# Attention, first score pass: three mask products of a head pair as one product of 384 columns

### What does this kernel compute?

```python
attn = jnp.einsum('bqhd,bkhd->bhqk', q_blhd, k_blhd) / jnp.sqrt(jnp.asarray(HD, dtype=x_bld.dtype))
mask = (jnp.arange(l)[None, :] <= jnp.arange(l)[:, None])[None, None]
neg_inf = jnp.finfo(attn.dtype).min
attn = jax.nn.softmax(jnp.where(mask, attn, neg_inf), axis=-1)
y_blhd = jnp.einsum('bhqk,bkhd->bqhd', attn, v_blhd)
```

### What does the change do?

The two early score products now follow the first late one directly. One mask product with the mask tile repeated three times covers columns 128 to 511 of bank 0, in place of three mask products of 128 columns. The second late product and its mask come last, as before.

```diff
-                    for k in range(2):
-                        h, wide = 2 * p + k, 512 * k
-                        near = 256 + 128 * k
-
-                        if k == 1:
-                            nc.tensor.matmul(psS[:, near:near + P], Q[:, par, h, 0:P], lat[:, par, 0, 0:P],
-                                             start=False, stop=False)
-                            nc.tensor.matmul(psS[:, near:near + P], S.identb[:], mask_s[:], start=False, stop=True)
-                        nc.tensor.matmul(psS[:, wide:wide + SEQ], Q[:, par, h, P:SEQ], lat[:, par, 0, :],
-                                         start=True, stop=False)
-                        last = nc.tensor.matmul(psS[:, wide + P:wide + SEQ], S.identb[:], mask_s[:],
-                                                start=False, stop=(k == 1))
-                        if k == 0:
-                            nc.tensor.matmul(psS[:, near:near + P], Q[:, par, h, 0:P], lat[:, par, 0, 0:P],
-                                             start=False, stop=False)
-                            nc.tensor.matmul(psS[:, near:near + P], S.identb[:], mask_s[:], start=False, stop=False)
+                    late = [Q[:, par, 2 * p + k, P:SEQ] for k in range(2)]
+                    early = [Q[:, par, 2 * p + k, 0:P] for k in range(2)]
+                    nc.tensor.matmul(psS[:, 0:SEQ], late[0], lat[:, par, 0, :], start=True, stop=False)
+                    nc.tensor.matmul(psS[:, SEQ:SEQ + P], early[0], lat[:, par, 0, 0:P], start=False, stop=False)
+                    nc.tensor.matmul(psS[:, SEQ + P:512], early[1], lat[:, par, 0, 0:P], start=False, stop=False)
+                    nc.tensor.matmul(psS[:, P:512].rearrange("p (b k) -> p b k", b=3), S.identb[:],
+                                     mask_s[:].unsqueeze(1).broadcast_to([P, 3, P]), start=False, stop=True)
+                    nc.tensor.matmul(psS[:, 512:512 + SEQ], late[1], lat[:, par, 0, :], start=True, stop=False)
+                    last = nc.tensor.matmul(psS[:, 512 + P:512 + SEQ], S.identb[:], mask_s[:],
+                                            start=False, stop=True)
                     last.then_inc(s_done, 1)
```

### What did one profiled run look like?

How to read it: one execution, slowest core, us unless ns; L and a number is a source line. 1 busy time by engine, 2 the same in 40 slices (tenths; PEclk the granted TensorE clock), 3 DMA queues, 4 the chain that set the end, 5 groups by cost and what they waited for, 6 DMA issues and landing times. The chain is left out here.

```text
span 2154.3 us, 35988 instructions
## 1 busy us (share of the span) xinstructions
PE 1754.3 (81%) x10811; PEld 1077.2 (50%) x10811; DVE 1454.9 (68%) x2845; ACT 1270.5 (59%) x2117; POOL 713.1 (33%) x827
## 2 busy tenths in 40 slices
PE   6799999999999998666754999766888888888777
PEld 4566666666666666344433777562333333333222
DVE  3455555555555555277785777644999999999778
ACT  2255555554555554466664777507777777777688
POOL 0122222211222222245554777613333333333122
PEclk9799999999999999788887999976999999999999
DMA  6222222222222222301114333250000000000001
GB/s 218 61 66 61 61 66 66 65 64 66 67 63 61 62 67 54 41 30 38 37 49 96 97 96 95 76 156 1 1 1 1 1 1 1 0 1 1 0 34 44
DMA packets 124348, 111.17 MB, mean 52 GB/s; under 512 B 26224, under 2 KB 116400, under 8 KB 123568
## 3 DMA queue, kind: packets, MB, share of 16 engines
q1 hardware_dynamic: 110560, 88.04, 16.4%
q0 software_dynamic: 9216, 19.02, 2.7%
q10 hardware_dynamic: 4496, 3.36, 0.7%
HBM read 31.51 MB, written 28.51 MB: 28 GB/s over the span
## 5 line engine op out<-in xcount | busy, mean ns | idle before, releaser
L559 POOL TENSOR_SCALAR_AFFINE_SELECT prob<-prob 128x512 f32<-128x512 f32 x256 | 164.7, 643 | 704.8 <-ACT prob L507 704.8
L507 ACT ACTIVATE prob<-psT 128x768 f32<-128x768 f32 x256 | 207.7, 811 | 271.5 <-PE psT L348 271.4
L600 DVE TENSOR_REDUCE mx<-psS 128x2 f32<-128x512 f32 x256 | 176.7, 690 | 240.4 <-PE psS L333 240.4
L2076 DVE TENSOR_TENSOR_SCAN K_s<-A_s,psD_s 128x514 f32<-128x514 f32 x262 | 318.8, 1217 | 23.6 <-ACT A_s L1924 21.6
L1804 PE MATMUL psY_s<-M_s,diag 128*128 128x512 f32 x520 | 266.1, 593 | 0.0
L331 PE MATMUL psS<-lat,Q 128*128 128x256 f32 x512 | 197.0, 385 | 38.2 <-DVE mx L602 33.3
L1790 PE MATMUL psC_s<-Ch,sel_s 128*128 128x512 f32 x262 | 146.2, 559 | 89.2 <-DVE M_s L2084 84.7
L1337 POOL DMA_INDIRECT rows_out<-yr_b,slot_b x160 | 163.1, 1019 | 84.0 <-issue 50.3
L1790 PEld LDWEIGHTS psC_s<-Ch,sel_s 128*128 128x128 f32 x262 | 49.3, 188 | 266.8 <-DVE M_s L2084 262.1
L1924 ACT ACTIVATE A_s<-dtx,negA 128x512 f32<-128x512 f32 x264 | 180.9, 710 | 0.2
L2084 DVE TENSOR_TENSOR M_s<-K_s,psC_s 128x512 f32<-128x512 f32 x261 | 172.4, 660 | 0.0
(11 more groups left out here) (383 smaller groups left out, 4298.1 us busy)
## 6 DMA issues: line engine op xcount, KB each, us to landing
Q<-Qh SPq DMA_DIRECT2D x512, 64.0 KB, 2.1
Q<-Ql SPq DMA_DIRECT2D x256, 64.0 KB, 2.1
rows_b<-rows_in SPq DMA_DIRECT2D x44, 260.0 KB, 2.8
routed<-rows_out SPq DMA_DIRECT2D x16, 512.0 KB, 4.7
out<-X SPq DMA_DIRECT2D x16, 256.0 KB, 2.0
X<-in_x SPq DMA_DIRECT2D x1, 3584.0 KB, 16.5
rows_out<-yr_b,slot_b POOLq DMA_INDIRECT x160, 2.4
rows_in<-tails SPq DMA_DIRECT2D x8, 256.0 KB, 6.0
```

The costliest lines, as they stand in the source:

```text
L507: nc.scalar.activation(prob[:, p % 4, :], psT[:, 0:768], ACT.Exp).then_inc(exp_done, 1)
L559: nc.gpsimd.affine_select(out=near, in_=near, compare_op=ALU.is_ge, fill=zero, base=0, pattern=[[0, 2], [0, 2], [1, P]], channel_multiplier=-1
L600: nc.vector.tensor_reduce(mx[:, 1, 2 * p:2 * p + 2], psS[:, :].rearrange("p (h q) -> p h q", h=2)[:, :, 0:SEQ], AX, ALU.max)
L2076: nc.vector.tensor_tensor_scan(K[:, k % 4, :, :].rearrange("p s t -> p (s t)"), A[:, k % ADEEP, :, :].rearrange("p s t -> p (s t)"), steps ...
```

### How long did it take before?

| | before |
|---|---|
| time, median of 3 runs | 2159.08 us (2154.39 to 2160.22) |
| the profiled execution | 2156.09 us, span 2154.3 us |
| TensorE busy, over the span | 1754.3 us (81%) |
| VectorE / ScalarE / GpSimd busy | 68% / 59% / 33% |
| stretch 300 to 500 us (attention): TensorE busy | 185.63 of 200 us, granted clock 1.00 |
| the same: VectorE, ScalarE, GpSimd busy | 108.36, 100.85, 39.92 us |
| score pairs in that stretch | 63 |
| late score product, 256 columns, mean | 385 ns, 512 times |
| its mask product, mean | 234 ns, 512 times |
| the two reductions of psS, mean | 690 and 414 ns, 256 times each |

### Did it help?

The edit saved 1.5% of the run time.

The changed kernel takes 2125.53 us (median of 4 runs, 2123.54 to 2126.17) where the kernel before, run beside it, takes 2157.98 us (2154.39 to 2160.22). The ratio is 0.985, with a 95% interval of 0.984 to 0.987: 32.5 us, or 1.5%, faster. The profiled execution after took 2126.17 us, its span is 2124.4 us.

A forecast was written before the change was run, and what follows sets the result against it. Attention was taken as bound by TensorE alternating with VectorE, score block length on the path. About 0.14 us saved per pair, 36 us over 256 pairs, times 0.7 gives 25 us off 2159 us: 2135 us, between 2120 and 2158 us.

The forecast's parts named there:

- nearly covered: Score block: first early product's weights load behind 256 columns, second late product's behind 384; saves about 0.14 us per pair.
- The rival that nothing changes: Score block: 0.08 us belongs to each 32-bit load anywhere; block stays 0.88 us, time 2159 us; chance 0.20 (within 0.3%).
- The way to a slower kernel: Score block: adjacent early products uncover another load, wide mask pays fully; 0.04 us more per pair, 2169 us; chance 0.10.
- a stretch of 0.88 us: Attention stage: score block from its first product to the first product of the transposed scores, claimed to lie on the path.
- 0.55 us of it to columns: Score block: its 1,280 columns explain some 0.55 us of 0.88 us, at 0.06 us for 128 more columns.
- four uncovered loads: Score block: 32-bit weights load behind mask products too short to hide them, 0.08 us four times, 0.33 us in all.
- 0.14 us per pair: Score block: saving of about 0.14 us of 0.88 us per pair, 36 us over 256 pairs.
- 0.7 of 36 us: Attention stage: share of the block saving expected to arrive, 25 us.
- The two waits that the prediction named: About two of a sequence's eight blocks end ahead of the maxima's trip through memory or VectorE's normalization; 0.7 arrives.
- the wait of the next score block for VectorE's second maximum reduction: Attention stage: next block's first weight load waited for the second reduction 39 times in 63 pairs.

### Why was the prediction right, and where its sizes were off?

**The main cause.** A 32-bit weight load runs while the product ahead of it runs, and TensorE waits for the part that this product does not cover. The kernel became 32.5 us faster mainly because two of four such loads in each block of score products now stand behind longer products. In the old order the three score products after a block's first, and the first transposed one, each had a mask of only 128 columns ahead of their load. The new order puts the first early product's load behind 256 score columns and the second late product's load behind 384 mask columns. The prediction said that these two loads would be nearly covered, and the runs bear it out: with the late product's load behind 256 mask columns the kernel took 2127.3 us, and with the same two mask products exchanged, so that 128 columns stood ahead, 2141.4 us. Widening three masks of the old kernel from 128 to 256 columns added 384 columns per pair and left the time where it was, 2157.2 us beside 2157.4 us: the columns ran under loads that were waited for anyway. With the score products side by side but three separate masks the kernel took 2139.5 us, so of the 32.5 us some 18 came with the score products side by side, which cover the first early load and also leave two passages fewer from a score product to a mask, and the other 14 with the wide mask, which covers the second late load.

**The rival that nothing changes** (the cost belongs to each 32-bit load wherever it stands) is refuted by the two kernels that differ only in the order of two mask products, 2127.3 and 2141.4 us. **The way to a slower kernel** (the two early products side by side uncover a load more, and the wide mask pays for its 384 columns in full) did not come: the second early product's load stood behind 128 columns before and stands behind 128 columns now, and the wide mask takes its 0.17 us, but the second late product's load runs under it.

**What a load costs: mis-sized, and the errors cancelled.** The prediction took a stretch of 0.88 us, from a block's first product to the first transposed one, gave 0.55 us of it to columns and the whole rest, 0.33 us, to four uncovered loads, 0.08 us each. The timeline after says less: a first late product, whose load found TensorE idle, has that load at 412.14, and the next load, which on this reading starts when that product does, is at 412.25. A load thus takes some 0.11 us, of which 128 columns (0.055 us, from 0.17 us for a mask of 384) leave about 0.055 uncovered. The Trainium skill, in "TensorE: Matmul & The Clock Gate", section "LDWEIGHTS (loading the stationary operand)", gives P / 1.2 ns for P weight columns, which for 128 makes an estimate of 107 ns; this trace agrees with its 0.11 us. Two loads covered are then 0.11 us of the 0.15 us that the block lost (1.20 to 1.05 us from the first score product to the second transposed one).

The other 0.04 us goes with a term that the prediction did not have, two passages from a 32-bit product to a bf16 mask where there were four. The timeline after shows where it may lie. The second early product's load begins 0.12 us after the load ahead of it (412.25 to 412.37). The wide mask's load begins 0.17 us after the load ahead of it (412.37 to 412.54), which is that load and the 128 columns of its product, 0.11 + 0.055 us. Over all 256 blocks the medians are 0.12 and 0.17 us. So a mask's load does not run under the 32-bit product ahead of it, as a 32-bit load does. That this is worth 0.02 us per passage is argued and not shown, since no run isolates it. A kernel with one such passage and three loads that wait, all masks at the end of the block, fits: its block took 1.09 us, where uncovering one load alone would make 1.105 us and a passage less some 1.085.

So the prediction's 0.14 us per pair came near the 0.15 us measured by luck: it booked both terms under uncovered loads. Its working has two slips besides: at its own 0.06 us per 128 columns the ten column groups make 0.60 us, not 0.55, and its stretch ended 0.04 us after the transposed scores' load began (412.11 to 412.15 in the timeline before), so most of the fourth load that it counted lay outside.

**What arrives: too low, and other waits than named.** The prediction let 0.7 of 36 us through, 25 us, and expected 2135 us, since about two of eight blocks of a sequence would end ahead of another wait: the maxima's trip through memory, or the normalization on VectorE. Measured, some 38.4 us were saved in the blocks, and the stage became 31.6 us shorter, 0.82 of them. TensorE's idle time ahead of score blocks rose by 3.7 us and ahead of the transposed scores by 2.3 us. The two waits that the prediction named hardly took anything back. What the trip through memory ended of the wait ahead of the transposed scores rose from 10.0 to 10.9 us over 32 sequences, where a whole block's saving lost in each would have been 32 x 0.15 = 4.8 us. The products behind the normalization waited 9.3 us before and after. What grew is the wait of the next score block for VectorE's second maximum reduction, from 33.3 to 39.4 us, while the other idle time there fell by 2.4 us. The prediction had described this wait, but charged nothing to it.

### What carries over to other kernels?

Where products with different 32-bit weights alternate with short ones, as here, the order decides how much of each load is seen: put a product with many columns ahead of the next load, and keep short products away from it. Merging short products helps here mainly by the columns that the merged one puts in front of a load, and hardly by there being fewer of them: exchanging two mask products, which changes no count, moved the time by 14 us. What of such a gain arrives is read from idle time in the two traces, not from the count of waits before.

### What was not expected of the hardware?

Product records mislead behind a short product: in the kernel with the wide mask behind the second late product, the first transposed product is recorded 0.03 us after the start of a 128-column mask (403.05 to 403.08), although its weights, whose load begins at 403.05 and by the changed kernel's trace takes some 0.11 us, can't all be there; a distance between recorded starts is safe only where the product at its end had its weights in time.

The Trainium skill, in "TensorE: Matmul & The Clock Gate", section "The mechanism", says in its list of what overlaps that weight loads overlap products in flight only where their row groups differ, and ahead of that list that a load for the background weight buffer is pulled ahead too. Here 32-bit loads of the whole 128 x 128 array overlap products of the whole array: with three masks widened, 384 added columns per pair, about 0.165 us, moved the block by no more than 0.01 us. The measurement decides against the first of the two; whether a background buffer is the way, no run here shows.
